# The first quad's front part among the turning of the weights, in a graph layer with routed experts

### Which function is being tuned?

```python
x = x + gnn(layernorm(x), adj, ...)      # x is (128 graphs, 128 nodes, 128)
x = x + ffn(layernorm(x), ...)           # 32 experts, one per token, by argmax of the router

def gnn(x, mask, w_se, b_se, conv1_w, bn1.., conv2_w, bn2.., w_msg, b_msg, w_ih, b_ih, w_hh, b_hh):
    xc = transpose(x, (0, 2, 1))
    h = relu(bn(conv1d(xc, conv1_w, 0), bn1..))          # 1 tap
    h = bn(conv1d(h, conv2_w, 8), bn2..)                 # 17 taps
    x_conv = transpose(relu(h + xc), (0, 2, 1))
    s = x @ w_se.T + b_se
    sq = sum(s * s, axis=-1)
    dist = sq[:, :, None] + sq[:, None, :] - 2.0 * einsum('bnd,bmd->bnm', s, s)
    A = exp(-dist) * mask
    msg = relu(x @ w_msg.T + b_msg)
    x_nmp = einsum('bnm,bmd->bnd', A, msg)
    gi = concatenate([x_conv, x_nmp], axis=-1) @ w_ih.T + b_ih
    gh = x @ w_hh.T + b_hh
    ...                                                  # GRU gates r, z, n
    return (1.0 - z) * nn_ + z * x
```

### What was edited?

- The loads are issued in another order: the taps of conv2 last of the weights and with a semaphore of their own (c2_loaded), the two variance vectors with one of theirs (bnv_loaded), the adjacency of quad 0 and x of quad 1 right behind the weights from SyncE; the small loads that GpSimd issued go to SyncE too. The router weights are centred before the batch-norm vectors are combined.
- The turning of the weights is cut in four calls on each engine, woven into step -1. On TensorE: groups 5, 6 after x is turned; 9, 4 ahead of conv1; 7, 8 after the projection; 0 to 3 between the messages and the distances. On ScalarE the high parts of 7, 8 and 0 to 3 stand together after the conversion of h1_less and ahead of the exponential; on VectorE the low parts of 5, 6, 9, 4 stand together ahead of step -1, those of 7, 8 ahead of the message sum, those of 0 to 3 behind it.
- The groups use other PSUM banks (WEIGHT_BANK), and the first convolution waits for each group's low part by itself.
- In the listing of tiles near the end, two semaphores are replaced by one that was there; the operations stay.

```diff
--- before.py
+++ after.py
@@ -55,9 +55,8 @@
-BANKS = (5, 6, 9, 4, 2, 3, 0, 1, 7, 8)
-WEIGHT_BANK = (0, 1, 2, 3, 4, 5, 6, 5, 6, 7)
+WEIGHT_ORDER = (5, 6, 9, 4, 7, 8, 0, 1, 2, 3)
+WEIGHT_BANK = (5, 6, 4, 1, 4, 5, 6, 0, 1, 7)
@@ -302,8 +301,8 @@
         x_loaded, adj_loaded, scattered = sems("x_loaded", 2), sems("adj_loaded", 2), sems("scattered", 2)
-        w_loaded, bn_loaded, b_loaded, bm_loaded, v_loaded, e_loaded, filled = (sem(n) for n in (
-            "w_loaded", "bn_loaded", "b_loaded", "bm_loaded", "v_loaded", "e_loaded", "filled"))
+        w_loaded, c2_loaded, bnv_loaded, bn_loaded, b_loaded, bm_loaded, v_loaded, e_loaded, filled = (sem(n) for n in (
+            "w_loaded", "c2_loaded", "bnv_loaded", "bn_loaded", "b_loaded", "bm_loaded", "v_loaded", "e_loaded", "filled"))
         pool_setup, bn_pow, bn_vec, bn_scaled, dve_setup, state_zero, b1_placed, padded = (sem(n) for n in (
...
@@ -411,6 +410,14 @@
+        def weight_cols(g):
+            return g * 512, g * 512 + (SE_ROWS if g == W_SMALL // 4 else 512)
+        def weights_ready(g):
+            return WEIGHT_ORDER.index(g) + 1
         def is_sorted(q):
@@ -447,8 +454,6 @@
             load_x(Quad(0))
-            sp.dma_start(c2_raw, a["L0_gnn_conv2_w"].rearrange("o i k -> o (i k)")).then_inc(w_loaded, 16)
-            sp.dma_start(c1_raw, a["L0_gnn_conv1_w"].rearrange("o i k -> o (i k)")).then_inc(w_loaded, 16)
             sp.dma_start(ih_raw.rearrange("p (g c) -> p g c", g=3),
@@ -456,9 +461,24 @@
+            sp.dma_start(c1_raw, a["L0_gnn_conv1_w"].rearrange("o i k -> o (i k)")).then_inc(w_loaded, 16)
             sp.wait_ge(zeroed, 1)
                 sp.dma_start(se_raw[r:r + 3, :], a["L0_gnn_w_se"]).then_inc(w_loaded, 16)
+            sp.dma_start(c2_raw, a["L0_gnn_conv2_w"].rearrange("o i k -> o (i k)")).then_inc(c2_loaded, 16)
+            load_adj(Quad(0))
+            for r in (0, 32, 64):
+                sp.dma_start(bse[r:r + 3, :], a["L0_gnn_b_se"].rearrange("(p o) -> p o", o=1)
+                             ).then_inc(v_loaded, 16)
+            load_x(Quad(1))
+            sp.dma_start(brout[:], a["L0_ffn_router_b"].rearrange("(o e) -> o e", o=1)
+                         .to_broadcast([128, EXPERTS])).then_inc(v_loaded, 16)
+            sp.dma_start(b1_nat[:], a["L0_ffn_b1"]).then_inc(v_loaded, 16)
+            for k in range(PARTS):
+                rows = slice(k * EXPERTS, (k + 1) * EXPERTS)
+                sp.dma_start(b1_parts[rows, :], a["L0_ffn_b1"]).then_inc(parts_loaded, 16)
+                sp.dma_start(b2_parts[rows, :], a["L0_ffn_b2"]).then_inc(parts_loaded, 16)
@@ -475,11 +495,11 @@
                 ahead, front, old = q + 2, q + 1, q + (-2)
-                if front.exists():
+                if front.exists() and q.n != -1:
                     load_adj(front)
-                if ahead.exists():
+                if ahead.exists() and q.n != -1:
@@ -554,17 +574,6 @@
             pool.wait_ge(bn_pow, 1)
-            for r in (0, 32, 64):
-                pool.dma_start(bse[r:r + 3, :], a["L0_gnn_b_se"].rearrange("(p o) -> p o", o=1)
-                               ).then_inc(v_loaded, 16)
-            pool.dma_start(brout[:], a["L0_ffn_router_b"].rearrange("(o e) -> o e", o=1)
-                           .to_broadcast([128, EXPERTS])).then_inc(v_loaded, 16)
-            pool.dma_start(b1_nat[:], a["L0_ffn_b1"]).then_inc(v_loaded, 16)
-            for k in range(PARTS):
-                rows = slice(k * EXPERTS, (k + 1) * EXPERTS)
-                pool.dma_start(b1_parts[rows, :], a["L0_ffn_b1"]).then_inc(parts_loaded, 16)
-                pool.dma_start(b2_parts[rows, :], a["L0_ffn_b2"]).then_inc(parts_loaded, 16)
             def routing_setup():
@@ -688,29 +697,26 @@
                 act.dma_start(vec[:, col:col + 1], a["L0_gnn_" + name].rearrange("(p o) -> p o", o=1)
-                              ).then_inc(bn_loaded, 16)
+                              ).then_inc(bnv_loaded if name.endswith("_v") else bn_loaded, 16)
             for col, name in ((V_IHR, "b_ih"), (V_HHR, "b_hh")):
-            for n, g in enumerate(BANKS):
-                act.wait_ge(w_turned, n + 1)
-                lo, hi = g * 512, g * 512 + (SE_ROWS if g == W_SMALL // 4 else 512)
-                if g == W_SMALL // 4:
-                    act.activation(wrout, bank[WEIGHT_BANK[g]][:, SE_ROWS:SE_ROWS + EXPERTS], ACT.Copy)
-                if g == W_MSG // 4:
-                    k = (W_MSG % 4) * 128
-                    act.activation(wmsg[:, 0:D], bank[g][:, k:k + 128], ACT.Copy)
-                act.activation(wt_hi[:, lo:hi], bank[WEIGHT_BANK[g]][:, 0:hi - lo], ACT.Copy).then_inc(w_hi, 1)
-            act.wait_ge(v_loaded, 16 * SMALL_ONES)
-            act.wait_ge(bn_vec, 2)
-            act.wait_ge(padded, 1)
+            def high_weights(*groups):
+                for g in groups:
+                    act.wait_ge(w_turned, weights_ready(g))
+                    lo, hi = weight_cols(g)
+                    if g == W_SMALL // 4:
+                        act.activation(wrout, bank[WEIGHT_BANK[g]][:, SE_ROWS:SE_ROWS + EXPERTS], ACT.Copy)
+                    if g == W_MSG // 4:
+                        k = (W_MSG % 4) * 128
+                        act.activation(wmsg[:, 0:D], bank[WEIGHT_BANK[g]][:, k:k + 128], ACT.Copy)
+                    act.activation(wt_hi[:, lo:hi], bank[WEIGHT_BANK[g]][:, 0:hi - lo], ACT.Copy).then_inc(w_hi, 1)
             act.wait_ge(template, 1)
             act.dma_start(tiles_v[RING - 1, EXPERTS - 1], fill_row).then_inc(filled, 16)
@@ -770,6 +776,8 @@
                     act.activation(xnT_hi[:, p, :], bank[2], ACT.Copy).then_inc(xnT_hi_ok, 1)
+                    if q.n == -1:
+                        high_weights(5, 6)
                     wait_quad(act, adjT_done, front)
@@ -790,6 +798,11 @@
                                    scale=0.5).then_inc(gh_ok, 1)
+                if q.n == -1:
+                    high_weights(9, 4)
+                    act.wait_ge(bn_vec, 2)
+                    act.wait_ge(padded, 1)
+                    act.wait_ge(v_loaded, 16 * SMALL_ONES)
                 if front.exists():
@@ -819,6 +832,8 @@
                     act.activation(h1_hi[:, p, 0:2, :, :], h1_less[:], ACT.Copy).then_inc(less_hi_ok, 1)
+                if q.n == -1:
+                    high_weights(7, 8, 0, 1, 2, 3)
                 if q.exists():
@@ -935,20 +950,30 @@
-            dve.wait_ge(bn_loaded, 16 * BN_VECTORS)
+            dve.wait_ge(bnv_loaded, 16 * 2)
             dve.tensor_scalar(vec[:, V_V1:V_V1 + 1], vec[:, V_V1:V_V1 + 1], EPS, None, ALU.add)
+            def low_weights(*groups):
+                for g in groups:
+                    dve.wait_ge(w_hi, weights_ready(g))
+                    lo, hi = weight_cols(g)
+                    dve.tensor_tensor(wt_lo[:, lo:hi], bank[WEIGHT_BANK[g]][:, 0:hi - lo], f(wt_hi[:, lo:hi]),
+                                      ALU.subtract).then_inc(w_lo, 1)
+            dve.wait_ge(w_loaded, 16 * 8)
+            link(dve.tensor_reduce(wr_mean[:], rout_raw, AX.X, ALU.add))
+            link(dve.tensor_scalar(wr_mean[:], wr_mean[:], 1.0 / D, None, ALU.mult))
+            dve.tensor_scalar(rout_raw, rout_raw, wr_mean[:], None, ALU.subtract).then_inc(router_centered, 1)
+            dve.wait_ge(bn_loaded, 16 * (BN_VECTORS - 2))
             dve.wait_ge(bn_pow, 1)
-            dve.wait_ge(w_loaded, 16 * 9)
-            link(dve.tensor_reduce(wr_mean[:], rout_raw, AX.X, ALU.add))
-            link(dve.tensor_scalar(wr_mean[:], wr_mean[:], 1.0 / D, None, ALU.mult))
-            dve.tensor_scalar(rout_raw, rout_raw, wr_mean[:], None, ALU.subtract).then_inc(router_centered, 1)
+            dve.wait_ge(c2_loaded, 16)
             dve.tensor_scalar(c1_raw, c1_raw, vec[:, V_S1:V_S1 + 1], None, ALU.mult)
@@ -963,11 +988,7 @@
-            for n, g in enumerate(BANKS):
-                dve.wait_ge(w_hi, n + 1)
-                lo, hi = g * 512, g * 512 + (SE_ROWS if g == W_SMALL // 4 else 512)
-                dve.tensor_tensor(wt_lo[:, lo:hi], bank[WEIGHT_BANK[g]][:, 0:hi - lo], f(wt_hi[:, lo:hi]), ALU.subtract
-                                  ).then_inc(w_lo, 1)
+            low_weights(5, 6, 9, 4)
@@ -1019,49 +1040,41 @@
                 dve.tensor_scalar(picks[:, n.par, TG:2 * TG], best_i[:, 0:TG], EXPERTS - 1, None,
                                   ALU.bitwise_and).then_inc(picked, 1)
 
-            listing = [0]
-
-            def listed_op(ins):
-
-                listing[0] += 1
-                ins.then_inc(list_step, 1)
-                dve.wait_ge(list_step, listing[0])
-
             late_flat = [t[:].rearrange("p e j -> p (e j)") for t in (offered, whole, offer, chosen)]
             list_rest, list_own, list_value, list_gone = (t[:, 0:EXPERTS] for t in late_flat)
             list_units, list_codes = ints[:, 0:EXPERTS], ints[0:1, EXPERTS:EXPERTS + LISTED * TG]
 
...
...
@@ -1248,6 +1260,8 @@
```

(86 more changed lines are left out.)

### What does the profiler show before the change?

The page is one execution under the profiler, slowest core; times in us unless marked ns, Lnnn a source line. Parts: engine busy times, 40 slices in busy tenths (PEclk is TensorE's granted clock), DMA queues, the critical chain, the costliest instruction groups (busy, mean ns, idle before and its releaser), DMA issues.

```text
span 993.1 us, 19992 instructions
## 1 busy us (share of the span) xinstructions
PE 906.8 (91%) x6067; PEld 791.3 (80%) x6067; DVE 689.8 (69%) x2245; ACT 465.5 (47%) x906; POOL 634.5 (64%) x706
## 2 busy tenths in 40 slices
PE   3899999999999999999999999999999999759880
PEld 3788888888888888888888888888888888537660
DVE  6366777777777887777777777777777778654430
ACT  3344444444444455555555555555555554324330
POOL 5545555555555557777777767777777775626774
PEclk9999999999999999999999999999999999569665
DMA  4104111111110111111111111111111112433310
GB/s 126 43 23 76 33 33 34 32 32 32 32 33 23 44 44 54 47 40 44 47 52 53 51 48 53 51 53 53 53 53 53 43 34 65 142 77 80 90 60 0
DMA packets 80444, 50.64 MB, mean 51 GB/s; under 512 B 15554, under 2 KB 76216, under 8 KB 80260
## 3 DMA queue, kind: packets, MB, share of 16 engines
q1 hardware_dynamic: 62002, 31.33, 11.8%
q0 software_dynamic: 9344, 16.69, 5.0%
q10 hardware_dynamic: 9042, 1.95, 1.2%
HBM read 30.92 MB, written 21.10 MB: 52 GB/s over the span
## 4 chain that ended last, share of the span: by engine, by line
PE 37%; POOL 22%; issue 18%; DVE 13%; ACT 7%; DMA 1%; ACTq 0%; POOLq 0%; DVEq 0%
PE psum L1373 9%; PE psum L1375 8%; PE psum L1374 8%; POOL out L620 5%; PE psum L1383 4%; DVE work L1285 4%; POOL sorted_rows L601 4%; POOL h_lo L660 3%; POOL work L665 3%; PE psum L1402 2%; PE psum L1413 2%; POOL xn L536 2%; POOL rstd L533 2%; PE psum L1505 2%; POOL att L672 2%
## 5 line engine op out<-in xcount | busy, mean ns | idle before, releaser
L1373 PE MATMUL psum<-h_hi,wt_hi 128*128 128x256 f32 x832 | 249.1, 299 | 0.0
L1375 PE MATMUL psum<-h_hi,wt_lo 128*128 128x256 f32 x832 | 238.4, 287 | 0.0
L1374 PE MATMUL psum<-h_lo,wt_hi 128*128 128x256 f32 x832 | 238.1, 286 | 0.0
L620 POOL DMA_INDIRECT out<-t_out,ids x156 | 158.6, 1016 | 77.0 <-issue 51.9
L1373 PEld LDWEIGHTS psum<-h_hi,wt_hi 128*128 128x128 f32 x832 | 158.0, 190 | 6.1 <-issue 3.8
L1375 PEld LDWEIGHTS psum<-h_hi,wt_lo 128*128 128x128 f32 x832 | 157.8, 190 | 0.0
L1374 PEld LDWEIGHTS psum<-h_lo,wt_hi 128*128 128x128 f32 x832 | 157.6, 189 | 0.0
L601 POOL DMA_INDIRECT sorted_rows<-row,slot x124 | 124.6, 1005 | 38.9 <-issue 35.3
L655 POOL TENSOR_TENSOR h_lo<-h,h_hi 128x256 fp32r<-128x256 f32 x32 | 23.5, 734 | 149.8 <-ACT h_hi L808 149.8
L1373 PE MATMUL psum<-xnT_hi,wt_hi 128*128 128x512 f32 (+1 forms) x160 | 68.2, 426 | 5.2 <-POOL xnT_lo L647 2.8
L770 ACT ACTIVATE xnT<-psum 128x512 f32<-128x512 f32 x32 | 19.2, 599 | 107.7 <-PE psum L1383 107.7
(11 more groups left out here) (237 smaller groups left out, 2298.0 us busy)
## 6 DMA issues: line engine op xcount, KB each, us to landing
rows_in<-sorted_rows SPq DMA_DIRECT2D x156, 66.0 KB, 1.9
x_nat<-in_x SPq DMA_DIRECT2D x32, 256.0 KB, 3.3
adj_nat<-in_adj SPq DMA_DIRECT2D x32, 256.0 KB, 2.9
out<-t_out,ids POOLq DMA_INDIRECT x156
sorted_rows<-row,slot POOLq DMA_INDIRECT x124
sorted_rows<-fill_row SPq DMA_DIRECT2D x20, 66.0 KB
work<-in_L_gnn_conv_w SPq DMA_DIRECT2D x1, 1088.0 KB
sorted_rows<-fill_row ACTq DMA_DIRECT2D x13, 66.0 KB, 1.6
```

What stands on the lines that cost most here:

```text
L620: pool.indirect_dma_start(out=out_rows[:, :], out_offset=bass.IndirectOffsetOnAxis(ap=ids[:, n.par, t:t + 1].bitcast(u32), axis=0), in_=t_ ...
L1373: pe.matmul(dst, wh, hi, start=start, stop=False)
L1374: pe.matmul(dst, wh, lo, start=False, stop=False)
L1375: return pe.matmul(dst, wl, hi, start=False, stop=stop)
```

### How long did it take before?

| | us |
|---|---|
| measured time, median of 3 (lowest to highest) | 994.27 (993.59 to 997.07) |
| the profiled execution's own time | 994.87 |
| its span in the trace | 993.1 |
| TensorE busy with matmuls | 906.8 (91% of the span) |
| VectorE busy | 689.8 (69%) |
| GpSimd busy | 634.5 (64%) |
| ScalarE busy | 465.5 (47%) |

### What did the forecast say?

It took the start of TensorE's nearly unbroken work, from about 32.5 us, as the bound: 6.8 us won at conv1 less 3.5 us of transposes gives 3.3 at conv2; it expected 3.5 in the end, 990.8 us, range 987.8 to 993.8.

### What happened to the run time?

About level: a run takes 0.3% less time than it did.

The changed kernel takes 992.19 us (median; 991.59 to 993.11), the kernel before measured beside it 995.92 us (993.59 to 997.07). The ratio is 0.997, with a 95% interval of 0.9962 to 0.9977: about 3.0 us less, 2.3 to 3.8. The two medians alone are 3.7 us apart, because 9 of the 17 executions of the kernel before lie at 995.9 us or more and the other 8 at 994.6 or less, and none of the changed kernel's lies above 993.2. The profiled execution of the changed kernel took 991.81 us with a span of 989.7 us (before: 994.87 and 993.1), so the two traces are 3.4 us apart at their ends.

The account below looks back on a forecast made before the run.

Parts of the forecast that it names:

- the likeliest case: Whole kernel: time within 0.5% of before, chance 0.70; faster by over 0.5% had 0.25, slower by over 0.5% 0.05.
- The shift that it counted on: First 45 us: conv1 6.8 us earlier, less 3.5 us for 16 transposes, leaves 3.3 us at conv2; 3.5 us expected in the end.
- The scaling ends near 15.6 us.: Weights ahead of conv1: scaling ends at 15.6 instead of 17.34 us, with powers and router taken ahead of the last batch-norm vector.
- The powers of the variances: Batch-norm chain before the scaling: powers taken ahead of the last batch-norm vector (12.39 us), helping scaling end at 15.6 us.
- Conv1 starts near 19.5 us, 6.8 us earlier.: Quad 0's first convolution: starts near 19.5 instead of 26.29 us, after scaling, tap sums and four low parts.
- its terms, 1.45 and four times 0.56 us: VectorE between scaling and conv1: tap sums and small vectors 1.45 us, then four low parts of 0.56 us each.
- The path from conv1 to conv2 grows by 3.5 us, for 16 transposes at 0.22 us.: TensorE ahead of the distances: turning groups 0 to 3 lengthens the path from 6.2 to about 9.7 us.
- If the dip moves off the convolution, another microsecond is won.: TensorE's busy stretch from about 32.5 us: granted clock was 0.94; earlier work may move that dip away, winning another microsecond.
- The other side: Slower case: taps land at 17 us or more, scaling starts later, 16 transposes come on top; about 997 us.

### Why was the prediction right, and where its steps were off?

The forecast was 990.8 us (987.8 to 993.8), most likely within 0.5% of before. The median is 992.19 us, 0.3% under before: inside the range, and the likeliest case. The mechanism was right: quad 0 starts earlier among the turning of the weights, part of it is given back ahead of the distances, and the rest stays. The shift that it counted on is 3.3 us by its terms (it then says 3.5 and gives no reason for the other 0.2); in the trace it is 2.7 us. That the two are so close is in part luck. Conv1 was won by 1.0 us less than forecast and the four groups behind the messages cost 1.1 us less; conv1's lower clock took 1.3 us that was not forecast, and the distances gave back 0.5 us that was not counted: 3.3 - 1.0 + 1.1 - 1.3 + 0.5 = 2.6 us at the attention product.

**The main cause.** The saving is made ahead of quad 1. Quad 0's conv1 starts 5.8 us earlier, since x is normalized, turned and split while the weights land and only four of the ten groups of weights come first; most of that is given back before the distances of quad 0. The rest passes through GpSimd (attention product, routing tables, x of quad 1) to the turning of quad 1, at 41.92 us instead of 44.60, and stays to the end. With the turning of the weights put back ahead of the first quad and only the new loads left, quad 1 was turned at 44.44 us and the time was 0.9992 of before (0.9981 to 1.0004). The whole change measured 0.997 (0.9962 to 0.9977), and the two intervals do not meet. So the weaving carries the gain, by the middle values 0.22 of the 0.30%. The loads' exact share is open: in the trace with the loads alone TensorE had a granted clock of 0.50 from 26 to 31 us, which cost 1.44 us in the messages and distances, so by the traces the loads may be worth 0.2 to 1.6 us of the 2.7; by the times they are worth 0.08%, at most 0.19%.

The path, step by step, from the two traces:

| step | before, us | changed, us | earlier by |
|---|---|---|---|
| weights scaled | 17.34 | 16.96 | 0.4 |
| conv1 starts | 26.29 | 20.48 | 5.8 |
| messages start | 30.06 | 25.55 | 4.5 |
| distances start (chain) | 31.42 | 29.30 | 2.1 |
| conv2 starts | 32.48 | 29.95 | 2.5 |
| attention product starts | 33.54 | 30.91 | 2.6 |
| quad 1 turned | 44.60 | 41.92 | 2.7 |

**"The scaling ends near 15.6 us."** Mis-sized: 16.96 us. The larger part is an overlap that was put at nothing: GpSimd's subtraction for the low part of x, which the weaving moved to 13.46 us, fell on the batch-norm operations. One of them took 1.11 us instead of 0.16. With the subtraction moved behind the tap sums, the operation was short again and the scaling ended at 16.06 us; the turning of quad 1 came 0.85 us earlier. The other 0.5 us were there even so. The powers of the variances, which were to be taken well ahead, started at 11.88 us instead of 12.68, only 0.8 us earlier: the chain of the changed kernel runs to them through VectorE's memset of dist_r (10.52 to 11.44 us). No run moved that memset.

**"Conv1 starts near 19.5 us, 6.8 us earlier."** It started at 20.48 us, 5.8 us earlier. The step from the end of the scaling was counted about right: its terms, 1.45 and four times 0.56 us, add up to 3.7 us, the 19.5 allows 3.9, and it took 3.5. The scaling, 1.4 us late, is the whole difference.

**"The path from conv1 to conv2 grows by 3.5 us, for 16 transposes at 0.22 us."** The path did grow by about that, 3.3 us (6.2 to 9.5 us), but this is a coincidence of three parts: 2.4 us for the four groups between the messages and the distances, 1.3 us in conv1 (next paragraph), and 0.4 us less from the distances to conv2. The mis-sized term is the price of a transpose. The 0.22 us was read from twenty that ran at half rate; the eight right behind them in the same trace, at 0.13 us each, show the other level:

```profile
21.54 1.05 PE L1365 MATMUL psum<-ident,rows_in 128*128 128x128 f32 x8
```

In the changed kernel the first twelve took 1.63 us, 0.14 each; with all 16 behind the distances they took 1.97 us, 0.12 each. The forecast had not seen that the last group shares a bank with group 8 either, but that wait left TensorE idle for only 0.16 us. Moving the four groups behind the distances brought the distances forward by 2.4 us.

**Not forecast: conv1 at half rate.** Its three matmuls and the projection's three stood 0.43 us apart instead of 0.23, 1.3 us by the time the distances' inputs were begun (5.8 us became 4.5). For 512 columns 0.43 us is the 1.2 GHz level and 0.23 us close to the 2.4 GHz one. TensorE had stood idle for 2.4 us right ahead, and had worked only in bits before. The idle time right ahead does not decide it alone: in the kernel before it was 2.8 us and the same matmuls stood 0.23 us apart, but there TensorE had turned weights from 17.34 to 23.46 us almost without a break. With transposes that give no result in the changed kernel's gaps the same matmuls stood 0.23 us apart, and quad 1 was turned 1.25 us earlier. The records give a granted clock of 1.00 in both cases, so the level is read from the distance between matmuls; with the four groups moved behind the distances the same matmuls, again 0.43 us apart, had a recorded clock of 0.50. The Trainium skill (TensorE: Matmul & The Clock Gate, Wait — 56ns, not 53.3ns?) gives 426.7 ns from start to start for 512 columns while the array is cold and 215.7 ns once it is warm; the trace's 0.43 us agrees with the first and its 0.23 us is near the second.

**"If the dip moves off the convolution, another microsecond is won."** It moved off: the granted clock was 0.94 from 31 to 60 us before and 1.00 after. The microsecond in conv2 was not won at the turning of quad 1, since conv2 of quad 0 is not what quad 1 waits for in the changed kernel. TensorE stood idle 1.23 us for GpSimd instead. With the routing tables computed in GpSimd's 11 us of idle time, TensorE turned quad 1 at 40.48 us without a wait. About 0.5 us did come back in the distances, which took 0.91 us in the chain instead of 1.43.

**The other side: "the taps land so late that the scaling starts later."** It did not happen: the scaling started at 15.36 us, straight after the batch-norm operations, with no wait for the taps.

What stays open: the traces of the five further kernels have the turning of quad 1 between 0.2 and 4.5 us ahead of before, and the four that keep the weaving and change one more thing all measured 0.35 to 0.38% faster than before. But their intervals overlap with one another and with that of the changed kernel, so steps of about 1 us are shown by the traces alone. The granted clock in the last 130 us varied from 0.67 to 0.74 between the traces, and may hide or add as much. The stretch from the last quad's statistics to the end took 205.3 us before, 204.4 in the changed kernel and 204.6 to 205.7 in the five others, which have the same listing of tiles as the changed kernel. So the 0.9 us that the two traces differ by there is no more than this scatter, and the exchange of semaphores in the listing shows no worth of its own.

### What carries over to other kernels?

A start-up can be filled by computing the first tile among the preparation of the weights, but follow the path to the end of the stage: of 5.8 us won at the first matmul 2.7 arrived, and the next 1.4 us lay in moving tables into the 11 us in which their engine stood idle. When work is pulled forward, ask what it now runs beside, whether a buffer that it shares makes it wait, and whether the price per operation that you use was measured at the level of TensorE's clock that it will have.

### What did the runs show of the hardware?

- A one-column operation of VectorE with both inputs in SBUF took 1.11 us instead of 0.16 while GpSimd ran a 1.27 us subtraction on SBUF operands. It ended (14.74 us) with the subtraction (14.73). In the three other kernels with the subtraction at that place one such operation took 1.15, 1.20 and 1.25 us; moving the subtraction removed it. The Trainium skill (SBUF — State Buffer, Who interferes with whom) says that a VectorE instruction with two SBUF inputs contends with a GpSimd instruction that reads SBUF, and that the later one is blocked to the end of the other; the trace agrees, with 1.11 us. By the same section one with at most one SBUF input, outside the modes that use two ports, does not contend, and the four low parts with one input in PSUM agree: 2.01 us with the subtraction beside them and 2.01 us without. One trace, that with the routing tables computed early, shows GpSimd held up as well: an operation of the tables that takes 0.29 us elsewhere took 1.25 us beside VectorE's 1.35 us scaling of the taps, which had started 0.25 us ahead of it. No run varied that.
- TensorE ran at half rate in two ways that look different in the records: with a granted clock of 0.50 (the messages in 2.50 us instead of 1.35, in the run with the loads alone), and with a granted clock recorded as 1.00 behind gaps in its work (0.43 us for 512 columns instead of 0.23). Short transposes in the gaps removed the second. The recorded clock does not tell the cases apart by itself: in another trace the same matmuls, at the same 0.43 us, had 0.50.
